# Moving a maximum and a reciprocal ahead of an output eviction, a residual sum to another chunk, and three evictions ahead of a norm

**Profiler page.** The page is one execution under the profiler, slowest core; times in us unless marked ns, Lnnn a source line. Parts: engine busy times, 40 slices in busy tenths (PEclk is TensorE's granted clock), DMA queues, the critical chain, the costliest instruction groups (busy, mean ns, idle before and its releaser), DMA issues. The chain is left out here.

```text
span 1863.4 us, 48218 instructions
## 1 busy us (share of the span) xinstructions
PE 1617.5 (87%) x16574; PEld 1233.4 (66%) x16574; DVE 1388.1 (74%) x4213; ACT 1172.3 (63%) x5394; POOL 1116.2 (60%) x1152
## 2 busy tenths in 40 slices
PE   6899999999988998899999999977989497899960
PEld 3566666666656775566666666665757497899960
DVE  5899999998885777788888888863774475475662
ACT  3888788887864443677777777753534265566640
POOL 3888888888653565656565656432227267760476
PEclk9999999999998998899999999978979699999985
DMA  3000000080000000000000000004001133342342
GB/s 108 13 8 13 8 13 7 8 225 2 2 2 1 1 1 4 4 5 4 6 4 5 4 6 2 2 2 125 27 24 60 40 96 100 107 131 75 100 126 75
DMA packets 116351, 72.03 MB, mean 39 GB/s; under 512 B 18832, under 2 KB 109968, under 8 KB 116112
## 3 DMA queue, kind: packets, MB, share of 16 engines
q1 hardware_dynamic: 98896, 47.85, 9.2%
q0 software_dynamic: 8192, 16.79, 3.2%
q10 hardware_dynamic: 9024, 4.33, 0.9%
HBM read 36.42 MB, written 32.51 MB: 37 GB/s over the span
## 5 line engine op out<-in xcount | busy, mean ns | idle before, releaser
L733 ACT ACTIVATE s_e<-bank,a_nmax 128x128 f32<-128x128 f32 (+1 forms) x2048 | 674.0, 372 | 161.8 <-DVE a_nmax L890 160.8
L1144 POOL TENSOR_TENSOR s_e<-s_e,a_rden 128x512 f32<-128x512 f32 (+1 forms) x512 | 443.2, 869 | 343.9 <-DVE a_rden L907 342.3
L733 ACT ACTIVATION_READ_ACCUMULATOR s_e<-bank,a_nmax 128x1 f32 x2048 | 475.9, 232 | 0.0
L543 PE MATMUL bank<-ident,s_e 128*128 128x128 f32 (+1 forms) x2048 | 326.0, 287 | 87.5 <-POOL s_e L1144 87.1
L543 PEld LDWEIGHTS bank<-ident,s_e 128*128 128x128 f32 (+1 forms) x2048 | 233.5, 147 | 234.8 <-POOL s_e L1144 197.1
L890 DVE TENSOR_REDUCE a_nmax<-bank 128x4 f32<-128x512 f32 (+1 forms) x512 | 283.4, 575 | 33.2 <-PE bank L524 33.0
L1842 ACT ACTIVATE f_he<-bank,f_w 128x128 f32<-128x128 f32 x608 | 173.4, 368 | 98.4 <-PE bank L1750 97.7
L899 DVE TENSOR_TENSOR s_eT<-bank,later 128x512 f32<-128x512 f32 x256 | 175.5, 685 | 47.0 <-PE bank L543 43.1
L2175 POOL DMA_INDIRECT f_h<-y_slots,f_slot_no x128 | 126.9, 992 | 113.3 <-DMA y_slots<-f_y 75.5
L903 DVE COPY s_eT<-bank 77x512 f32<-77x512 f32 x256 | 173.2, 676 | 15.6 <-PE bank L543 15.2
L1750 PE MATMUL bank<-f_xT,f_w 128*128 128x128 f32 x1216 | 166.3, 281 | 13.1 <-issue 10.9
(11 more groups left out here) (187 smaller groups left out, 2666.9 us busy)
## 6 DMA issues: line engine op xcount, KB each, us to landing
f_x<-x_slots SPq DMA_DIRECT2D x152, 64.0 KB
y_slots<-f_y SPq DMA_DIRECT2D x152, 64.0 KB
x_slots<-zeros SPq DMA_DIRECT2D x1, 4608.0 KB, 29.0
s_xin<-in_x SPq DMA_DIRECT2D x16, 256.0 KB, 2.9
f_xin<-in_x SPq DMA_DIRECT2D x16, 256.0 KB, 2.9
out<-xr ACTq DMA_DIRECT2D x16, 256.0 KB
x_slots<-zeros SPq DMA_DIRECT2D x1, 3072.0 KB, 13.3
x_slots<-zeros SPq DMA_DIRECT2D x1, 2048.0 KB, 26.9
```

The source lines that it names most:

```text
L543: last = nc.tensor.transpose(ps_t[j % 2][0:keys, bcols(b)], e[:, j, b, :], w.ident[:, :])
L733: last = nc.scalar.activation(e[:, j, b, :], ps_s[j][:, b * keys:b * keys + keys], ACT.Exp, bias=nmax[:, j, b:b + 1], accum_out=den[:, n % ...
L1144: nc.gpsimd.tensor_tensor(e[:, j, :, :], e[:, j, :, :], by, ALU.mult).then_inc(e_scaled, 1)
```

**Old kernel.**

| what | value |
|---|---|
| time, median of 3 runs (range) | 1859.11 us (1854.96 to 1861.88) |
| profiled execution: its time, its span | 1865.63 us, 1863.4 us |
| busy share: TensorE, VectorE, ScalarE, GpSimd | 87%, 74%, 63%, 60% |
| first attention, 260 to 460 us: TensorE, VectorE, ScalarE, GpSimd busy | 192.64, 181.32, 163.05, 164.12 us of 200 |
| second attention, 780 to 980 us: the same | 184.29, 174.18, 155.26, 120.17 us of 200 |
| granted TensorE clock in both of these stretches | 1.00 |

**Reference program.**

```python
def _mha(x, y, ..., causal):
    xn, yn = _ln(x, lnx_g, lnx_b), _ln(y, lny_g, lny_b)
    q = jnp.einsum('bsc,hcd->bhsd', xn, wq)
    k = jnp.einsum('btc,hcd->bhtd', yn, wk)
    v = jnp.einsum('btc,hcd->bhtd', yn, wv)
    a = jax.nn.softmax(jnp.einsum('bhsd,bhtd->bhst', q, k) * D ** (-0.5), axis=-1)
    if causal:
        a = a * mask
    o = jnp.einsum('bhst,bhtd->bhsd', a, v)
    x_out = x + o @ li1_w + li1_b
    h = jax.nn.gelu(_ln(x_out, ln3_g, ln3_b) @ li2_w + li2_b, approximate=False)
    return x_out + h @ li3_w + li3_b

x = _ln(xx, ln1_g, ln1_b)
x = x + _mha(x, x, a1..., causal=True)
x = _ln(x, ln2_g, ln2_b)
return x + _mha(x, ee, a2..., causal=False)
```

**Change tried.** In both blocks VectorE now does the fourth `maxima` and the second `reciprocal` of a chunk before `normalise`, not behind it. In the second block GpSimd does `residuals` in the fourth chunk of a group (c == 3) and not in the second. At the end of the first MLP VectorE takes three of the second block's first projections before the last two norms, not behind them.

```diff
@@ attention, vector_stage, chunk(n)
                 if n > 0:
                     take_turned(n - 1, 3)
                 reciprocal(n, 0)
-                if n > 1:
-                    normalise(n - 2)
                 if n > 0:
                     maxima(n, 3)
                 reciprocal(n, 1)
+                if n > 1:
+                    normalise(n - 2)
                 place(n, "B")
@@ attention, vector_stage
-            link.take_first, link.first_maxima = take_first, first_maxima
+            NEXT = FIRST + 3 if not self_attn else FIRST
+
+            def take_next():
+                for i in range(FIRST, NEXT):
+                    take_v(0, i, 0)
+
+            link.take_first, link.first_maxima, link.take_next = take_first, first_maxima, take_next
@@ attention, vector_stage, program
-                    for i in range(FIRST, NP):
+                    for i in range(NEXT, NP):
                         take_v(0, i, 0)
@@ attention, gpsimd_stage, norms(n)
-                if self_attn and c == 3 and g > 0:
-                    residuals(g)
-                if not self_attn and c == 1:
+                if c == 3 and (g > 0 or not self_attn):
                     residuals(g)
@@ mlp, vector_stage, program
                 if g == G - 1:
                     behind.first_maxima()
+                    behind.take_next()
                 dve.wait_ge(front.rstd_done, g + LEAD + 1)
                 ahead_norm(g + LEAD)
                 norm_y(g)
```

**Effect.** The edit saved 0.89% of the run time.

The changed kernel took 1843.2 us (median of 4 runs, 1841.19 to 1843.92) against 1860.49 us for the kernel before in the same comparison; the ratio is 0.9911 with a 95% interval of 0.9888 to 0.9934.

A forecast was written before the change was run, and what follows sets the result against it. Each attention was taken as a ring of 64 chunks between VectorE and TensorE, bounded by whichever wait comes last. Terms 41 - 25 - 1 = +15 us gave 1874 us, 8 times in 10 between 1848 and 1894.

The forecast's parts named there:

- the first two terms: First block slower by 64 x 0.64 = 41 us; second block faster by 32 x 0.33 + 32 x 0.45 = 25 us.
- The push on the eviction: First block: fourth maximum and second reciprocal go ahead of the output's eviction, starting it and the k matmuls 0.6 to 0.7 us later.
- no slack is left: First block: the k projection starts right behind the output's eviction, so the whole delay reaches it, 0.64 us a chunk.
- VectorE then limits: Second block: with TensorE's 0.60 us wait gone, VectorE's idle time caps the gain at 0.33 us in half the chunks.
- the way to the other side: First block recovers half its delay, second gains the whole 0.60 us: 20 - 38 = -18, 1841 us; faster by over 0.5%: chance 0.20.
- The three evictions save about 1 us once: Passage from first MLP to second block: moving three evictions ahead of the last norms gains about 1 us, once.
- GpSimd idles there: Second block: the residual sum moves to another chunk on GpSimd, where that engine idles; no gain was counted for it.

**Why the prediction was wrong.**

The forecast was 41 us lost in the first block, 25 us won in the second and 1 us at the passage between the MLP and the second block, so 15 us slower. Measured it was 17 us faster. The main cause is the new order in the second block: alone it made the kernel 39.6 us faster (1823.63 against 1863.26 us). The signs of the first two terms were right; all three sizes were wrong, and all to the same side. Which term outweighed the other was what decided.

**First block, 41 us forecast, 24 to 32 measured.** The mechanism was right: the k projection waits for the output's eviction, and the maximum and the reciprocal now stand ahead of that eviction. With the first block alone back in its old order the changed kernel fell from 1843.2 to 1814.36 us, and its evictions stretch over 527.7 us and not 551.5. The push on the eviction, 0.64 us, was about right too: it is the distance between starts, 0.58 us behind the maximum and 0.08 behind the reciprocal. (The durations that the prediction named, 0.68 and 0.1 to 0.2 us, add up to 0.8 to 0.9 and not to 0.64.) The step that failed is "no slack is left", by which all of the 0.64 us reached the k projection. Before, the eviction itself waited for the values' matmuls: it started 0.23 us behind the reciprocal's start where an instruction that waits for nothing starts 0.08 us behind, so 0.15 us of the delay was free. The k matmuls started 0.14 us behind the eviction's end (317.34 to 317.48), now 0.06 us (314.61 to 314.67), a slack of 0.08 us, and the eviction is 0.03 us shorter. 0.66 - 0.15 - 0.08 - 0.03 is 0.40 us, and the k projection did move from 1.06 to 1.46 us behind the first reciprocal. The projection, no longer overlapped with the one in front, takes 1.13 us and not 1.04. Together that is 0.49 us; a steady group of four chunks grew from 33.46 us (316.65 to 350.11) to 35.36 (305.25 to 340.61), 0.48 us a chunk. Up to the 57th eviction this cost 26.5 us; the last seven spacings took 56.0 us and not 58.6, which leaves the 24 of the trace. The granted clock was higher there (0.94, 565 to 605 us, where the kernel before had 0.89, 540 to 580 us); that this made the end shorter was not tried.

**Second block, 25 us forecast, 40 measured.** The mechanism was right: the second reciprocal starts 0.45 us behind the first (1008.13, 1008.58) and not 1.29 us, GpSimd scales both pieces in a row, TensorE's two transposes run back to back, and its 0.60 us wait is gone. With the reciprocal alone moved ahead of the eviction the kernel took 31.0 us less. The step that failed is "VectorE then limits": it gave half of the chunks only 0.33 us of idle time on VectorE and counted 0.45 us for the others. The rows do not allow that split, as 25 waits of 0.33 us and 38 of 0.70 us do not fit into some 51 chunks without sharing them. VectorE's waits in the kernel before in the two chunks of a steady group that have the 0.33 us wait, 911 to 919 and 927 to 935 us (start us, us, engine, line, output<-input, count, [idle before]):

```profile
915.25 0.69 DVE L877 COPY s_v<-bank 77x512 f32<-77x512 f32 x1 [0.33 <-PE bank L497]
...
918.44 0.29 DVE L928 TENSOR_TENSOR xo<-bank,xo 128x128 f32<-128x128 f32 x1 [0.31 <-PE bank L586]
...
930.76 0.69 DVE L877 COPY s_v<-bank 77x512 f32<-77x512 f32 x1 [0.33 <-PE bank L497]
...
932.51 0.86 DVE L890 TENSOR_REDUCE a_nmax<-bank 128x4 f32<-128x308 f32 x2 [0.74 <-PE bank L524]
```

These chunks had 0.64 and 1.07 us, the other two of the group 0.83 and 0.97, so each could give up the whole 0.60. VectorE did not become the limit: in the full change the four chunks still have listed waits of 0.31, 0.39, 0.61 and 0.60 us, while TensorE is busy 197.36 of 200 us. One more wait is not listed at all, that of the eviction for the values' matmuls, 0.15 us a chunk. The maximum fills it: with the maximum alone moved, the second reciprocal came 0.18 us earlier and the kernel took 13.6 us less. In the full change a steady group of four chunks shrank from 31.53 us to 29.19 (913.59 to 942.78), 0.58 us a chunk, nearly the whole of the 0.60. The prediction had named this as the way to the other side, the whole 0.60 us gained and 38 us, beside a first block that recovers half of its delay, 1841 us in all, and gave faster only 0.20. That 1841 lies near the 1843.2 measured is partly chance: it counted nothing for the passage, and the recovery behind the eviction did not take place, as the steady chunks of the first block kept their 0.48 us.

**The passage, 1 us forecast, 11 measured.** "The three evictions save about 1 us once" had no row and no sum behind it. TensorE there stood for the evictions of v and q, which stood behind two norms on VectorE (3.62 us in the kernel before, and 5.47 us where the matmuls ahead ran at full clock), and later 4.75 us for the scaling, which stood behind the residual sums on GpSimd. With the three evictions alone moved the k projection behind the first wait started 3.2 us earlier, the granted clock from 731 to 743 us was 1.00, where it was 0.56 to 0.72 in five kernels with the old passage, the projection took 0.80 us and not 1.40, and the kernel took 11.5 us less. With the residual sum alone moved the second wait was 2.31 us and the kernel took 4.6 us less. The Trainium skill, "TensorE: Matmul & The Clock Gate", section "What's actually happening", says that TensorE's clock is gated, down to 1.2 of 2.4 GHz, by how busy the engine has lately been; the trace agrees, as in the kernel with the second block's fourth maximum alone moved, which has the wait of 5.47 us, the granted clock was 1.00 in the 12 us in which the wait began and 0.56, near the lower of the two levels, in the 12 us in which it ended. "GpSimd idles there" was right for the steady groups, whose length the residual sum did not change, and wrong for the first group.

The parts alone won 39.6 + 11.5 + 4.6 = 55.7 us. The three together, with the first block in its old order, won 48.9 us (1814.36 against 1863.26), so 6.8 us of the parts overlap; the traces, over the passage and the second block, show it too, with 41 + 9 + 7 = 57 us alone and 51 together. The first block's order takes 24 us of that back by the traces, 29 by the medians of the two changed kernels, and 32 if each is set against the kernel before of its own comparison (1860.49 and 1863.26 us), which gives the 17 us measured.

**What to carry to other kernels.**

The same reorder in two stages with the same code can have opposite signs: ask in each stage who waits first for what is moved back, and who waits for what is moved ahead. Here the best version measured, 1814.36 us, has the new order in the second block only, beside the moved residual sums and the three moved evictions. Price an inserted instruction by the distance between the starts of its neighbours, and look for waits of less than 0.2 us between rows, which a list of waits leaves out: one of 0.15 us took up about 10 us of the first block's delay. Read idle time chunk by chunk: a list of waits says how often each occurs, not which of them fall into the same chunk. And read the passages between stages row by row before calling them small: here a wait of 5.47 us on TensorE was paid a second time in the granted clock behind it, 0.56.

**What the runs showed of the hardware.**

VectorE's rows overlap: behind a reciprocal of 0.17 us the next instruction started after 0.08 us, and behind a maximum of 0.66 us after 0.58 us. The Trainium skill, "VectorE: DVE Perf Modes", section "The DRAIN you can't avoid", says that a next operation that is not held starts before the pipe has emptied; the rows agree, as the next row starts 0.08 to 0.09 us before the one in front ends. In the second block the fourth maximum took 0.44 us ahead of the eviction and 0.47 behind it, and the eviction 0.72 us in the full change and 0.75 before; why was not tried.
